# Output projection in three single-pass products of high and low parts, and inverse visits of two chunks side by side

**Profile.** How to read it: one execution, slowest core, us unless ns; L and a number is a source line. 1 busy time by engine, 2 the same in 40 slices (tenths; PEclk the granted TensorE clock), 3 DMA queues, 4 the chain that set the end, 5 groups by cost and what they waited for, 6 DMA issues and landing times. The chain is left out here.

```text
span 2877.9 us, 122805 instructions
## 1 busy us (share of the span) xinstructions
PE 2639.5 (92%) x52272; PEld 2247.6 (78%) x52272; DVE 2384.9 (83%) x5006; ACT 1826.2 (63%) x5749; POOL 1222.5 (42%) x1048
## 2 busy tenths in 40 slices
PE   1589999999999999999999999999999999958898
PEld 1377888888888888888888888888888888834555
DVE  7678878888888888888888888888888888568996
ACT  1366767777777777777777777777777777511121
POOL 2478763434343434343433434343434343365520
PEclk8799999999999999999999999999999999978999
DMA  5221111111111111111111111111111111152321
GB/s 195 91 76 51 39 41 36 44 36 37 35 38 36 42 36 43 36 44 36 33 47 33 43 36 44 36 44 36 44 36 35 35 28 42 59 197 94 105 65 44
DMA packets 92834, 153.27 MB, mean 53 GB/s; under 512 B 16966, under 2 KB 60661, under 8 KB 91107
## 3 DMA queue, kind: packets, MB, share of 16 engines
q1 hardware_dynamic: 69491, 111.65, 13.6%
q0 software_dynamic: 12288, 24.19, 2.7%
q10 hardware_dynamic: 10512, 9.57, 1.0%
HBM read 114.38 MB, written 40.37 MB: 54 GB/s over the span
## 5 line engine op out<-in xcount | busy, mean ns | idle before, releaser
L1383 DVE SCALAR_TENSOR_TENSOR p_y<-p_xr,cw,p_y 128x512 f32<-128x512 f32 x768 | 651.4, 850 | 60.4 <-ACT p_y L1101 42.3
L740 PE MATMUL p_psF<-xnS,w_hl 128*128 128x512 f32 x1536 | 421.9, 410 | 22.7 <-PEq L628 11.1
L1655 POOL TENSOR_TENSOR p_Wr<-p_Ws,p_rho 128x512 f32<-128x512 f32 x96 | 134.3, 1420 | 604.0 <-ACT p_Ws L1198 603.9
L740 PEld LDWEIGHTS p_psF<-xnS,w_hl 128*128 128x128 f32 x1536 | 273.9, 191 | 81.4 <-DVE p_ATP L1427 18.4
L1637 POOL TENSOR_TENSOR p_E<-p_E,p_sj 128x512 f32<-128x512 f32 x128 | 157.8, 1252 | 275.6 <-DVE p_sj L1409 275.4
L922 PE MATMUL p_psO<-p_wout,p_ont 128*128 128x256 f32 x1024 | 248.0, 397 | 1.2 <-ACT p_ont L1211 1.2
L1678 POOL TENSOR_TENSOR p_O<-p_OG,p_sm 128x512 f32<-128x512 f32 x128 | 131.3, 1048 | 236.0 <-DVE p_sm L58 235.8
L1098 ACT ACTIVATE p_xr<-p_psF 128x512 f32<-128x512 f32 x256 | 153.8, 601 | 118.2 <-PE p_psF L740 117.2
L800 PEld LDWEIGHTS p_psI<-p_Dc,p_M 32*32 32x32 f32 x16384 | 172.4, 105 | 65.9 <-issue 57.4
L1204 ACT ACTIVATE p_O<-p_OG 128x128 f32<-128x128 f32 x512 | 152.1, 298 | 111.0 <-POOL p_OG L1672 108.9
L922 PEld LDWEIGHTS p_psO<-p_wout,p_ont 128*128 128x128 f32 x1024 | 196.1, 197 | 29.9 <-ACT p_ont L1211 1.7
(11 more groups left out here) (322 smaller groups left out, 6563.3 us busy)
## 6 DMA issues: line engine op xcount, KB each, us to landing
p_ab<-decays SPq DMA_DIRECT2D x64, 512.0 KB, 5.5
w_raw<-in_w_in SPq DMA_DIRECT2D x16, 768.0 KB, 4.0
p_wgu<-in_w_gu SPq DMA_DIRECT2D x60, 176.0 KB
expert_out<-p_ye ACTq DMA_DIRECT2D x73, 128.0 KB, 1.8
expert_in<-p_zero SPq DMA_DIRECT2D x16, 512.0 KB, 6.7
p_xe<-expert_in SPq DMA_DIRECT2D x60, 128.0 KB
p_wd<-in_w_down SPq DMA_DIRECT2D x60, 88.0 KB
p_wout<-in_w_out SPq DMA_DIRECT2D x16, 256.0 KB
```

Of the source, the lines that this page charges most:

```text
L740: m = pe.matmul(b4(psF[f % 2][:, :]), w_hl[:, wp, kt, ty * P:(ty + 1) * P], xnS[:, xp, kt, :].rearrange("p (b t) -> p b t", b=B)[:, :, c * ...
L1383: m = dve.scalar_tensor_tensor(y[:, ty, :, :], xr[:, ty, :, tap:tap + P], cw[:, ty, tap:tap + 1], y[:, ty, :, :], ALU.mult, ALU.add)
```

**Starting point.**

| quantity | value |
|---|---|
| time, median of 3 runs | 2878.8 us (2876.62 to 2879.53) |
| profiled execution's own time | 2879.69 us |
| its span in the profile | 2877.9 us |
| busy: PE / PEld / DVE | 2639.5 (92%) / 2247.6 (78%) / 2384.9 us (83%) |
| busy: ACT / POOL | 1826.2 (63%) / 1222.5 us (42%) |
| mean granted clock | 0.971 |

**Computes.**

```python
mixed = silu(causal_conv(xn @ w_qkv))          # q, k: 16 heads, v: 32 heads, 128 wide
q, k = l2norm(q) * 128 ** -0.5, l2norm(k)
beta, g = sigmoid(xn @ w_b), -exp(A_log) * softplus(xn @ w_a + dt_bias)
for each token:                                # state Sm is 128x128 per sequence and head
    Sm = Sm * exp(g)
    Sm = Sm + outer(k, (v - k @ Sm) * beta)
    o = q @ Sm
og = o * silu(xn @ w_z)
on = og * rsqrt(mean(og * og) + 1e-6) * norm_w
x = x + on.reshape(B, S, 32 * 128) @ w_out + moe(xn) + shared_mlp(xn)
```

**Modification.**

`ont` and the scaled `wout` become pairs of FP32R tiles, a high and a low part. `project_out` multiplies high by high, high by low and low by high, where it had one FP32 product. ScalarE writes the high part of `ont`; a new function on VectorE, `out_low`, subtracts it from PSUM to give the low one. `project_out` runs one step later (g-3), and levels 2 and 5 of the inverse cross a step's border. On TensorE a product of one chunk's inverse now stands directly beside one of the next chunk's. The tile `ab` is dropped: the decays land in `E` and are scanned in place. `OG` is dropped: the gated output is written over `O1`, and its squares over `zs`. All engines have a new order, in the loop and behind it. The diff is cut: the orders of ScalarE's and GpSimd's loops and all parts behind the loop are left out.

```diff
-KEYS, QUERIES, VALUES1_T, KEYS_T, VALUES0_T, EX_IN, PRODUCTS0, PRODUCTS1, QUERIES_T, VALUES1, EX_GATE, Z0, VALUES0, Z1, EX_UP, EX_DOWN = PLACES
+KEYS, QUERIES, KEYS_T, EX_IN, VALUES1_T, QUERIES_T, VALUES0_T, PRODUCTS0, PRODUCTS1, EX_GATE, VALUES1, VALUES0, EX_UP, Z1, Z0, EX_DOWN = PLACES
 VALUES_T = (VALUES0_T, VALUES1_T)
 UNIT_PLACES = (EX_IN, EX_GATE, EX_UP, EX_DOWN)
 ORDERS = dict(
-    filled=((KEYS, 0), (QUERIES, 0), (VALUES1_T, 1), (KEYS_T, 0), (VALUES0_T, 1), (EX_IN, 0), (PRODUCTS0, 0), (PRODUCTS1, 0), (QUERIES_T, 0), (VALUES1, 0),
-        (EX_GATE, 0), (Z0, 0), (VALUES0, 0), (Z1, 0), (EX_UP, 0), (EX_DOWN, 0)),
-    drained=((EX_DOWN, 1), (KEYS, 0), (QUERIES, 0), (VALUES1_T, 1), (KEYS_T, 0), (VALUES0_T, 1), (EX_IN, 0), (QUERIES_T, 0), (VALUES1, 0), (EX_GATE, 0), (Z0, 0),
-        (VALUES0, 0), (EX_UP, 0), (Z1, 0)),
-    inverse_mm=(("x2", 1), ("x6", 2), ("y6", 2), ("y2", 1), ("x3", 1), ("y3", 1), ("x4", 1), ("y4", 1), ("x5", 1), ("x1", 0), ("y1", 0), ("y5", 1)),
-    inverse_sb=((6, 2), (2, 1), (3, 1), (4, 1), (1, 0), (5, 1)),
-    inverse_d=((2, 1), (3, 1), (4, 1), (1, 0), (5, 1)),
+    filled=((KEYS, 0), (QUERIES, 0), (KEYS_T, 0), (EX_IN, 0), (VALUES1_T, 1), (QUERIES_T, 0), (VALUES0_T, 1), (PRODUCTS0, 0), (PRODUCTS1, 0), (EX_GATE, 0),
+        (VALUES1, 0), (VALUES0, 0), (EX_UP, 0), (Z1, 0), (Z0, 0), (EX_DOWN, 0)),
+    drained=((KEYS, 0), (QUERIES, 0), (KEYS_T, 0), (EX_IN, 0), (VALUES1_T, 1), (QUERIES_T, 0), (VALUES0_T, 1), (EX_GATE, 0), (VALUES1, 0), (VALUES0, 0), (EX_UP, 0),
+        (Z1, 0), (Z0, 0), (EX_DOWN, 0)),
+    inverse_mm=(("y2", 1), ("y5", 2), ("x3", 1), ("x6", 2), ("y3", 1), ("y6", 2), ("x1", 0), ("x4", 1), ("y1", 0), ("y4", 1), ("x2", 0), ("x5", 1)),
+    inverse_sb=((5, 2), (3, 1), (6, 2), (1, 0), (4, 1), (2, 0)),
+    inverse_d=((3, 1), (4, 1), (1, 0), (5, 1), (2, 0)),
 )
...
-        OG = sb("OG", [P, 2, B, P])
         so = sb("so", [P, 2, B])
-        ont = sb("ont", [P, 2, B, P])
+        ont = sb("ont", [P, 2, 2, B, P], F32R)
+        wout_hl = sb("wout_hl", [P, 2, 2, D], F32R)
...
             def decays_in(g):
 
-                wait(sp, "scan", g - 1, 2)
-                sp.dma_start(ab[:, :, :, :].rearrange("p v b t -> p v (b t)"),
+                wait(sp, "atp", g - 1, 4)
+                wait(sp, "rho", g - 1, 1)
+                sp.dma_start(E[:, :, :, :].rearrange("p v b t -> p v (b t)"),
                              adram[2 * (g // NC):2 * (g // NC) + 2, g % NC, :].partition_broadcast(P)).then_inc(s["ab_in", g % 2], 16)
...
             def project_out(g, batches):
 
                 if batches[0] == 0:
-                    wait(pe, "ont", g, 2)
+                    wait(pe, "onl", g, 2)
                     pe.wait_ge(wo_ready, g // NC + 1)
                 for b in batches:
                     for v in range(2):
-                        m = pe.matmul(psOO[:, b * D:(b + 1) * D], ont[:, v, b, :], wout[:, v, :], start=(v == 0), stop=(v == 1))
+                        for op, wp in ((0, 0), (0, 1), (1, 0)):
+                            m = pe.matmul(psOO[:, b * D:(b + 1) * D], ont[:, op, v, b, :], wout_hl[:, wp, v, :], start=(v == op == wp == 0), stop=(v == op == 1))
...
             def step(g):
                 project(g, 0)
                 if g >= 1:
-                    level_x(g - 1, 2)
+                    level_y(g - 1, 2)
+                if g >= 2:
+                    level5_y(g - 2)
+                project(g, 1)
+                if g >= 3:
+                    project_out(g - 3, (0, 1))
+                    project_out(g - 3, (2, 3))
+                turn_keys(g)
+                if g >= 1:
+                    level_x(g - 1, 3)
                 if g >= 2:
                     level6_x(g - 2)
                     queries_state(g - 2, 0)
-                project(g, 1)
+                    queries_state(g - 2, 1)
+                if g >= 1:
+                    level_y(g - 1, 3)
+                if g >= 2:
+                    level6_y(g - 2)
+                expert(g, EX_IN)
                 if g >= 1:
                     turn_values(g - 1, 1)
-                if g >= 2:
-                    level6_y(g - 2)
-                if g >= 1:
-                    level_y(g - 1, 2)
-                if g >= 2:
-                    queries_state(g - 2, 1)
-                turn_keys(g)
+                turn_queries(g)
                 if g >= 2:
                     solve(g - 2, 0)
                     solve(g - 2, 1)
                 if g >= 1:
-                    level_x(g - 1, 3)
+                    turn_values(g - 1, 0)
                 if g >= 2:
                     within(g - 2, 0)
-                if g >= 1:
-                    turn_values(g - 1, 0)
-                    level_y(g - 1, 3)
-                if g >= 2:
                     within(g - 2, 1)
-                expert(g, EX_IN)
                 products(g, 0)
                 products(g, 1)
+                if g >= 2:
+                    state_update(g - 2, 0)
+                expert(g, EX_GATE)
+                if g >= 2:
+                    state_update(g - 2, 1)
+                project(g, 3)
+                project(g, 2)
+                if g >= 1:
+                    keys_state(g - 1)
+                level_x(g, 1)
                 if g >= 1:
                     level_x(g - 1, 4)
-                if g >= 2:
-                    state_update(g - 2, 0)
-                turn_queries(g)
-                project(g, 3)
-                if g >= 2:
-                    state_update(g - 2, 1)
-                expert(g, EX_GATE)
+                level_y(g, 1)
                 if g >= 1:
                     level_y(g - 1, 4)
+                expert(g, EX_UP)
+                project_z(g, (2, 3))
                 project_z(g, (0, 1))
-                project(g, 2)
-                project_z(g, (2, 3))
                 if g >= 2:
                     turn_out(g - 2)
-                expert(g, EX_UP)
+                expert(g, EX_DOWN)
+                level_x(g, 2)
                 if g >= 1:
                     level5_x(g - 1)
-                level_x(g, 1)
-                if g >= 2:
-                    project_out(g - 2, (0, 1))
-                    project_out(g - 2, (2, 3))
-                if g >= 1:
-                    keys_state(g - 1)
-                expert(g, EX_DOWN)
-                level_y(g, 1)
-                if g >= 1:
-                    level5_y(g - 1)
...
                 wait_filled(act, g, f)
-                wait(act, "og", g - 2, 2)
+                wait(act, "so", g - 2, 2)
                 act.activation(zs[g % 2][:, :, 2 * half:2 * half + 2, :], psF[f % 2][:, :].rearrange("p (b v t) -> p v b t", b=2, v=2), ACT.Silu).then_inc(s["drained"], 1)
...
                 wait(act, "rstd", g - 1, 1)
                 wait(act, "og", g, v + 1)
                 for b in range(B):
-                    m = act.activation(O1[:, v, b, :], OG[:, v, b, :], ACT.Square, accum_out=so[:, v, b:b + 1])
+                    m = act.activation(zs[g % 2][:, v, b, :], O1[:, v, b, :], ACT.Square, accum_out=so[:, v, b:b + 1])
                 m.then_inc(s["so"], 1)
 
             def out_turned(g, v):
                 if v == 0:
                     wait(act, "outp", g - 1, 1)
                 wait(act, "ot", g, v + 1)
-                act.activation(ont[:, v, :, :], b4(psO[v][:, :]), ACT.Copy).then_inc(s["ont"], 1)
+                act.activation(ont[:, 0, v, :, :], b4(psO[v][:, :]), ACT.Copy).then_inc(s["ont"], 1)
...
-                dve.tensor_tensor_scan(flat(E[:, v, :, :]), flat(ab[:, v, :, :]), flat(identr[:, :, :]), 0.0, ALU.mult, ALU.add).then_inc(s["scan"], 1)
+                dve.tensor_tensor_scan(flat(E[:, v, :, :]), flat(E[:, v, :, :]), flat(identr[:, :, :]), 0.0, ALU.mult, ALU.add).then_inc(s["scan"], 1)
...
                     dve.wait_ge(wo_in, g // NC * 16 + 16)
-                    dve.tensor_scalar(wout[:, :, :], wout[:, :, :], normw[:, 0:1], float(P) ** 0.5, ALU.mult, ALU.mult).then_inc(wo_ready, 1)
+                    link(dve.tensor_scalar(wout[:, :, :], wout[:, :, :], normw[:, 0:1], float(P) ** 0.5, ALU.mult, ALU.mult))
+                    link(dve.tensor_copy(wout_hl[:, 0, :, :], wout[:, :, :]))
+                    dve.tensor_tensor(wout_hl[:, 1, :, :], wout[:, :, :], wout_hl[:, 0, :, :].bitcast(F32), ALU.subtract).then_inc(wo_ready, 1)
+
+            def out_low(g, v):
+
+                wait(dve, "ont", g, v + 1)
+                dve.tensor_tensor(ont[:, 1, v, :, :], b4(psO[v][:, :]), ont[:, 0, v, :, :].bitcast(F32), ALU.subtract).then_inc(s["onl"], 1)
...
             def step(g):
+                conv(g, 0)
                 if g >= 1:
-                    history(g - 1, 0)
-                decays(g, 0)
-                if g >= 1:
-                    level(g - 1, 1)
+                    level(g - 1, 2)
                 if g >= 3:
                     gather_out(g - 3)
                 if g >= 2:
                     residual(g - 2, 0)
-                conv(g, 0)
```

(129 more changed lines are left out.)

98 lines of the change are left out of this document (42 added, 56 removed).

**Estimate beforehand.** TensorE was taken to bound the loop. Output projection -33, fewer switches -35, stalls for ScalarE's copies +20 and waits for VectorE +10 summed to -38 us, so 2841 us, between 2800 and 2882 us.

**Outcome.** The edit cost 8.8% of the run time.

| | before | after |
|---|---|---|
| time, median | 2879.16 us (10 runs, 2871.14 to 2881.60) | 3128.34 us (9 runs, 3114.42 to 3144.24) |
| ratio | | 1.0876 (95%: 1.0851 to 1.0901) |
| span of the profiled execution | 2877.9 us | 3117.8 us |
| PE / DVE busy | 92% / 83% | 86% / 81% |
| mean granted clock | 0.971 | 0.932 |

The change makes the kernel 249 us slower. Counted from VectorE's first decay scan to that of the last step, the loop took 2326 us before and 2573 us after, 247 us more; so nearly all of it lies in the loop. A step took 36.87 us (mean of the same 48 of the 64 steps in all that follows) and takes 40.94 us.

The account below looks back on a forecast made before the run.

Parts of the forecast that it names:

- TensorE bounds the loop, and what leaves its list shortens the step: Main loop: matmuls busy 390.54 of 400 us, so removed TensorE work shortens the step unless the new orders make it wait.
- Output projection 0.5 us a step cheaper on TensorE: `project_out`: 24 single-pass products, at most 3.20 us, replace eight FP32 products of 3.72 us; 33 us less in all.
- Up to 35 us from fewer switches into 32x32 products: Inverse visits: about eight groups a step become five, each switch costing some 0.18 us; up to 0.5 us a step saved.
- 0.3 us a step for each y that waits for ScalarE's copy of its x: Back-to-back x and y visits of levels 1 and 4: stalls covered by only one 0.75 us visit; 20 us added.
- VectorE from 86% to 92% busy, and 0.1 to 0.2 us a step of waits for its late results: Loop: two added subtractions, 1.4 us a step, make late VectorE results hold TensorE more often; 10 us added.
- The way to the other side, waits of over 1.5 us a step for VectorE and ScalarE, 2910 us: Loop: TensorE's waits exceed the 1.0 us a step removed, giving a time near 2910 us; chance of slower 0.11.
- Startup and the part behind the loop move by a few us: Outside the loop: startup and the part after it should change by only a few us.

**Why the prediction was wrong.**

The forecast was 2841 us, 38 us faster; the kernel took 3128 us, 249 us slower, 9%.

**The main cause** is the supply of TensorE's instructions, in the run of four inverse visits that the new order makes. They are 512 records (weight loads and matmuls), issued in 2.7 us. Instructions arrive in blocks of 256, and from one block border to the next it takes about 3.6 us (median 3.68 us over the waits of more than 0.2 us) where these visits use up a block in 1.33 us. So TensorE stops for 2.0 to 2.4 us in most steps, mostly in the middle of a visit. The waits at block borders grew from 21 to 160 us in 48 steps, 2.9 us a step, and the granted clock then falls to its half level of 1.2 GHz, for 195 us in 48 steps where it had been none. That is 4.1 us a step, in which at most 2.0 us of work are lost. Together they give up to 4.9 us a step; the step grew by 4.07 us. Three pairs of runs show the cause. With the new orders but the old FP32 output projection the kernel still took 3119 us. In the kernel before, 96 more 32x32 products a step took it to 3276 us in one run and to 3092 us in six places, the same work. In the kernel after, leaving out half of the products of two levels, 87 us of work, gave back 182 us. How the 249 us divide between the stops and the clock was not measured apart.

The steps of the prediction, one by one:

- *TensorE bounds the loop, and what leaves its list shortens the step.* The first half is right: before the change it was 97.6% busy (390.54 of 400 us). The second half failed. It counted what TensorE executes and took for granted that instructions are there. The old order had its visits apart, most with 128-wide work behind them that uses few instructions in a long time: 2 stops of over 1 us in 48 steps, against 64.
- *Output projection 0.5 us a step cheaper on TensorE.* Right, and a little more: 3.72 us became 3.03 us. But it did not reach the end: with these products and the two tiles dropped, in the old order of TensorE, the kernel took 2919 us against 2876 us. Once in four steps VectorE has the next head's weights to convert as well, its level 1 comes late, TensorE waits up to 2.2 us, and half clock can follow. As often, TensorE waits up to 1.2 us for ScalarE's gate values; which part of that kernel brings this wait is open.
- *Up to 35 us from fewer switches into 32x32 products.* This is the step that failed most. It booked the joining of visits as a gain and set no cost of instruction supply against it, and this cost the 2.9 us of waits and up to 2.0 us of half clock a step. The price of a switch was read rightly (0.18 us). Whether the switches themselves were saved was not measured apart. The Trainium skill, "TensorEngine Tiling (Array Packing)", Key Properties, says that changing the tiling mode drains TensorE; that fits the 0.18 us in the trace before.
- *0.3 us a step for each y that waits for ScalarE's copy of its x.* Such waits hardly show after the change, as the stops cover them. With half of two levels left out they came to light: 52 waits of 0.30 us, one a step. The size was fair, and it was small beside the wait that no one had listed.
- *VectorE from 86% to 92% busy, and 0.1 to 0.2 us a step of waits for its late results.* The 92% does not follow from its own terms: 1.4 us more in a step of 36.9 us makes 89%, or 91% in the shorter step that was forecast. VectorE's work grew by 2.0 us, from 31.5 to 33.5 us a step (342.08 and 327.74 us in 400 us, times the step), but the share fell to 82%, as the step grew more. TensorE's waits for it were underrated: between 400 and 2400 us they were 27 us in all before and 65 us after, or 0.5 and 1.3 us a step. So this term measured 0.8 us a step, not 0.1 to 0.2 us.
- *The way to the other side, waits of over 1.5 us a step for VectorE and ScalarE, 2910 us.* The direction was right, the mechanism was not the main one: "issue" at the `level_y` products alone took 108 us between 400 and 2400 us, against the 65 us for VectorE, and the clock was not in it.
- *Startup and the part behind the loop move by a few us.* Right: the loop took 247 of the 249 us.

The clock can double the price of a hole. At 1027 to 1030 us TensorE stood still, and the next 5 us have a mean granted clock of 0.66; the 24 gate products took 4.61 us instead of about 3.2. It does not matter what the hole is made of: with a state product moved ahead so that it waited 1.91 us for VectorE, the next 24 products took 4.62 us. But not every hole has that effect: one step later the same wait was 2.25 us, and the 24 products took 3.12 us. The Trainium skill, "TensorE: Matmul & The Clock Gate", HAM oscillation, describes a kernel that falls to half clock again behind every wait for data, and its waits last 3 to 5 us. The trace agrees only in part: the stops here are of 1 to 2.5 us for the most part and for instructions, and half clock came within 5 us of 40 of the 64 at block borders between 400 and 2400 us.

What stays open is an order that keeps the new products and loses nothing. Two attempts to part the four visits made it slower (3148 and 3276 us), because the state product ahead of them had hidden a wait for VectorE's first level, and, in the second, because other waits were new and block fetches came behind data transfers. An earlier start of those transfers was not tried.

**What to carry to other kernels.**

Before small matmuls are put side by side to save switches, count instructions as well as microseconds: here, with 5.2 ns an instruction in 32x32 visits (256 in 1.33 us), 256 instructions had to last some 3.6 us, so a visit of 128 needs long, wide matmuls around it. An "issue" gap in the middle of a run is looked up against the instruction queue's transfers before any other engine is blamed. And a hole of about 2 us in TensorE's work is priced at up to twice its length, as the granted clock may fall behind it, while filling it with work taken from elsewhere only helps if that work was not hiding another wait.

**What was not expected of the hardware.**

- TensorE's instructions arrive one block ahead at most: between 400 and 2400 us no block's fetch began more than 3 us before the border ahead of it. At the stops it begins a median of 1.1 us after that border and takes 1.07 us, and TensorE resumes 1.37 us after the landing.
- Late fetches go with data transfers. Between 400 and 2400 us before the change, a fetch began more than 3 us after the border 31 times, with a median of 807 KB moved on the data queue in the 6 us ahead of it (0 KB for the other blocks). The transfer ends as the fetch begins: a median of 233 KB in the last 1 us before it, and of 15 KB in the first 1 us behind. With the visits spread there was a stop of 3.6 us of this kind. That the transfers hold the fetch back is read from these times; no run moved a transfer to test it, and a few late fetches had no traffic ahead of them.
- A hole of 2 us can drop the clock whether it comes from instructions or from VectorE; before the change no hole in the loop was of 1.5 us (the longest stop at a border between 400 and 2400 us was 1.35 us), and the clock stayed at 1.00.
